# Edge one-hots of a graph kernel built by GpSimd per tile instead of by VectorE per four tiles

**Profile.** How to read it: one execution, slowest core, us unless ns; L and a number is a source line. 1 busy time by engine, 2 the same in 40 slices (tenths; PEclk the granted TensorE clock), 3 DMA queues, 4 the chain that set the end, 5 groups by cost and what they waited for, 6 DMA issues and landing times.

```text
span 1829.8 us, 22981 instructions
## 1 busy us (share of the span) xinstructions
PE 1593.3 (87%) x7110; PEld 879.4 (48%) x7111; DVE 920.3 (50%) x2224; ACT 501.2 (27%) x1607; POOL 521.8 (29%) x548
## 2 busy tenths in 40 slices
PE   5989999997697999999993396769699899999698
PEld 3534444445444646455552273624244455555455
DVE  8888888887644343443443035988732101011322
ACT  1134444447421414132230112511210211111233
POOL 5843333333332332222233721637500000000000
PEclk9999999998798999999996597679899999999899
DMA  7030101005424233232213472656525222210020
GB/s 307 6 102 20 57 24 59 24 8 131 121 56 129 63 88 79 59 105 56 70 47 93 117 259 70 176 145 185 166 69 189 69 75 69 97 53 28 8 62 18
DMA packets 132571, 162.74 MB, mean 89 GB/s; under 512 B 62041, under 2 KB 74601, under 8 KB 132114
## 3 DMA queue, kind: packets, MB, share of 16 engines
q1 hardware_dynamic: 105888, 116.45, 20.6%
q0 software_dynamic: 18752, 29.91, 6.3%
q10 hardware_dynamic: 7858, 15.44, 2.6%
HBM read 145.87 MB, written 15.88 MB: 88 GB/s over the span
## 4 chain that ended last, share of the span: by engine, by line
PE 64%; DMA 16%; DVE 12%; issue 5%; ACT 2%; POOL 1%; DVEq 0%; ACTq 0%; POOLq 0%; SPq 0%
PE psum L377 62%; DMA tab_sorted<-rec,pos 12%; DVE arena L2572 2%; DMA tab_w<-xT,pair 1%; DVE ring L1329 1%; DVE stats L468 1%; DMA ring<-tab_h,sd_t 1%; DVE ring L1264 1%; PE psum L1008 1%; DMA arena<-tab_h,sd_t 0%; PE psum L2231 0%; DMA arena<-tab_w 0%; DVE arena L1332 0%; DVE arena L1238 0%; DVE ring L1236 0%
## 5 line engine op out<-in xcount | busy, mean ns | idle before, releaser
L377 PE MATMUL psum<-arena 128*128 128x24 bf16 (+8 forms) x2026 | 324.0, 317 | 30.2 <-DVE arena L654 12.9
L377 PE MATMUL psum<-arena,ring 128*128 (+1 forms) x1504 | 327.3, 364 | 8.8 <-issue 6.3
L377 PE MATMUL psum<-xT,ring 128*128 128x384 f32 x928 | 318.6, 505 | 10.0 <-ACT ring L3006 4.2
L377 PE MATMUL psum<-ring,arena 128*128 128x512 f32 (+1 forms) x592 | 271.4, 605 | 8.7 <-DVE ring L654 3.9
L377 PEld LDWEIGHTS psum<-arena 128*128 128x128 bf16 (+5 forms) x2026 | 198.6, 149 | 162.0 <-issue 74.1
L377 PE MATMUL psum<-ring,xT 128*128 128x512 f32 x552 | 251.1, 607 | 2.5 <-DMA bc<-in_wide 1.4
L377 PEld LDWEIGHTS psum<-xT,ring 128*128 128x128 f32 x928 | 182.1, 198 | 140.2 <-issue 29.1
L377 PEld LDWEIGHTS psum<-arena,ring 128*128 128x128 bf16 (+1 forms) x1504 | 140.2, 115 | 127.4 <-issue 28.4
L1059 ACT ACTIVATE ring<-ring 128x128 f32<-128x128 f32 x416 | 123.3, 298 | 179.8 <-DVE ring L1329 179.8
L2114 POOL DMA_INDIRECT tab_sorted<-rec,pos x104 | 100.0, 961 | 237.2 <-DMA tab_sorted<-rec,pos 224.6
L377 PEld LDWEIGHTS psum<-ring,arena 128*128 128x128 f32 (+1 forms) x592 | 102.6, 187 | 135.3 <-issue 134.2
(11 more groups left out here) (455 smaller groups left out, 1600.1 us busy)
## 6 DMA issues: line engine op xcount, KB each, us to landing
ring<-in_L_ffn_w SPq DMA_DIRECT2D x22, 1024.0 KB, 8.0
ring<-in_L_gnn_m_w SPq DMA_DIRECT2D x8, 1024.0 KB, 5.9
ring<-in_L_ffn_expert_weights SPq DMA_DIRECT2D x8, 1024.0 KB, 5.3
ring<-tab_key ACTq DMA_DIRECT2D x24, 256.0 KB, 3.2
ring<-in_L_gnn_Wv SPq DMA_DIRECT2D x5, 1024.0 KB, 5.1
tab_w<-xn SPq DMA_DIRECT2D x6, 768.0 KB, 15.1
ring<-in_L_gnn_Ww SPq DMA_DIRECT2D x4, 1024.0 KB, 17.3
ring<-in_L_gnn_wq SPq DMA_DIRECT2D x4, 1024.0 KB, 5.6
```

The source lines that it names most:

```text
L377: return nc.tensor.matmul(o, a, b, start=start, stop=stop)
```

**Starting point.**

| what | value |
|---|---|
| time, median of 3 | 1833.54 us |
| profiled execution: its own time / its span | 1831.71 us / 1829.8 us |
| busy over the span | PE 87%, DVE 50%, ACT 27%, POOL 29% |
| L1329, VectorE, first pass over a tile's PSUM | x104, 127.2 us, mean 1223 ns |
| L1337, VectorE, sum over half of the heads | x104, 70.3 us, mean 676 ns |
| L1152, GpSimd, scatter to tab_w | x104, busy 107.7 us, idle before 199.9 us (160.8 of it until an earlier scatter had landed) |
| 120 to 390 us of the span | PE busy 260.39 us, DVE 236.39, ACT 117.42, POOL 91.74; granted clock 1.00 |

**Reference program.**

```python
# one score per edge and head, from a GATv2-like pair of projections
u = xn @ Ww_src ; v = xn @ Ww_dst + bw        # (384, 8 heads * 128)
score[e, h] = leaky_relu(u[src[e], h] + v[dst[e], h]) @ Wa + ba
w[src[e], dst[e], h] = score[e, h]            # a table of 384*384 pairs, masked where no edge is
# softmax over the table, then a weighted sum of xn @ Wv + bv
```

**Patch.** GpSimd builds `edge_is` with two operations per tile (one for each end of the edges), six tiles ahead, in the loop that issues the scatters. VectorE builds it once, for the first four tiles. TensorE waits for it at every tile.

```diff
+        HOT_AHEAD = UN - 2                      # 6
@@ TensorE, edge loop
-                    if k == 0:
-                        pe.wait_ge(hote_made, 2 * i + j + 1)
+                    pe.wait_ge(hote_made, T + 1)
@@ GpSimd
+            def hot_edges(T):
+                j, k = T // TB % 2, T % TB
+                for s_ in range(2):
+                    last = nc.gpsimd.tensor_scalar(edge_is[:, j, k, s_, :], iota[:, 0:P], key_rq[:, s_, T:T + 1], None, ALU.is_equal)
+                last.then_inc(hote_made, 1)
+
+            pool.wait_ge(hote_made, TB)
+            for T in range(TB, HOT_AHEAD):
+                hot_edges(T)
             for q in range(ST):
                 pool.wait_ge(w_ready, q + 1)
+                if q + HOT_AHEAD < ST:
+                    hot_edges(q + HOT_AHEAD)
                 if 1 <= q <= ST - TB:
                     pool.wait_ge(w_landed, 16 * q)
                 nc.gpsimd.indirect_dma_start(tab_w, ...)
@@ VectorE
             def hot_keys(g, j):
                 V.tensor_scalar(node_is[:, j]..., keyb[:, j, :], node_id[:, 0:1], None,
                                 ALU.is_equal).then_inc(hot_made, 1)
-                V.tensor_tensor(edge_is[:, j]..., iota_b..., key_rq_b..., ALU.is_equal).then_inc(hote_made, 1)
+
+            def first_hot_edges():
+                V.tensor_tensor(edge_is[:, 0]..., iota_b..., key_rq_b[:, 0:2 * TB]...,
+                                ALU.is_equal).then_inc(hote_made, TB)
@@
             hot_keys(0, 0)
+            first_hot_edges()
```

More of the change, by code:

```diff
@@ L1237, in hot_keys @@
                                 ALU.is_equal).then_inc(hot_made, 1)
-                V.tensor_tensor(edge_is[:, j].rearrange("p t s n -> p (t s) n"), iota_b[:].unsqueeze(1).broadcast_to([P, 2 * TB, P]),
-                                key_rq_b[:, bass.ds(2 * TB * g, 2 * TB)].unsqueeze(2).broadcast_to([P, 2 * TB, P]),
-                                ALU.is_equal).then_inc(hote_made, 1)
+            def first_hot_edges():
+                V.tensor_tensor(edge_is[:, 0].rearrange("p t s n -> p (t s) n"), iota_b[:].unsqueeze(1).broadcast_to([P, 2 * TB, P]),
+                                key_rq_b[:, 0:2 * TB].unsqueeze(2).broadcast_to([P, 2 * TB, P]),
+                                ALU.is_equal).then_inc(hote_made, TB)
             def tile_chunks():
```

**Predicted.** The prediction took GpSimd's chain of scatters, 2.83 us per tile, to bound the stage. 9 us saved less 3.6 at the start less 1 for stretched issues gave about 4 us gained: 1829.5 us, range 1824.5 to 1836.

**After the run.** About level: a run takes 0.38% less time than it did.

The change makes the kernel faster: 1824.92 us (median of 9, 1820.10 to 1826.41) against 1830.67 us (median of 9, 1826.84 to 1836.79) for the kernel before. The ratio is 0.9962, with a 95% interval of 0.9948 to 0.9976, so 0.38% or 7.0 us of 1830.67 by the ratio. The profiled execution took 1826.41 us, its span is 1824.3 us (1829.8 before).

The account below looks back on a forecast made before the run.

Parts of the forecast that it names:

- GpSimd's chain of scatters ends the stage: Edge loop: GpSimd's scatters, each waiting for the last to land, set the stage's end at 2.83 us per tile.
- 2.83 us per tile remain: Edge loop after the change: each scatter still takes 0.96 us of issue plus 1.87 us of waiting until it has landed.
- The pace of the loop: Edge loop: TensorE alone needs 2.78 us per tile, so the loop then runs a little ahead of the scatters.
- VectorE's operation costs about 9 us: Edge loop: VectorE's one-hot operation, once in four tiles, stretches scatter issues and delays scores; the change takes those 9 us away.
- Little of TensorE's gain reaches the end: End of the edge loop: TensorE's faster loop helps little, because the scatters keep 2.83 us per tile.
- GpSimd's two operations per tile hide in its waits: Steady edge loop: two added operations of 0.60 us each lie inside the 1.87 us landing wait and cost nothing.
- three times 1.2 us at the start: Start of the edge loop: tiles 4, 5 and 6 are built ahead of scatter 0, costing 3.6 us.
- The 1 us that the sum had: Edge loop: VectorE's remaining one-hot operation may still stretch some scatter issues, 1 us in all.
- What follows hangs on the last scatter: Behind the edge loop: what follows moves with the last scatter, so the about 4 us gained carry through.
- The strongest opposite case: Edge loop: GpSimd's operations, slowed by VectorE, outgrow its idle time; 0.1 us per tile gives 10 us, about 1840 us.

**Why the prediction was right in its direction and too small.**

The main cause of the outcome: GpSimd leaves the edge loop 13.2 us earlier (its first scatter behind it starts at 411.13 instead of 424.36 us), and GpSimd's chain of indirect scatters is what ends the first 1020 us of the program. That chain is shown to be the bound: with two scatters underway instead of one behind the loop, and the edge loop left as it is, the kernel after fell to a ratio of 0.9769 (0.9752 to 0.9787), and TensorE's wait at the end of the stretch from 47.0 to 12.9 us. That its earlier start shortens the program is shown too, but only in part: with GpSimd held back behind the loop, so that it started 22.7 us later than in the kernel after, the ratio rose from 0.9962 to 1.0010 (0.9992 to 1.0029), by about 8.8 us. At that rate 13.2 us would make 5 of the 7.0 us (an estimate from these two ratios; their intervals leave 2.5 us either way).

The prediction forecast 1829.5 us, about 4 us of gain; measured were 1824.92 us and a ratio of 0.9962 (0.9948 to 0.9976), 7.0 us. Two errors stand against each other in it. The gain at the end of the edge loop was 13.2 us, three times what it had, and only about half of that reached the end, where it had all of it. That the forecast is only 3 us off is in part luck. Point by point:

- That GpSimd's chain of scatters ends the stage, and not the arithmetic of the loop: right. TensorE stood idle for 48.7 us at 1036 us in the kernel before, and starting its transposes after the softmax 4.1 us earlier than in the kernel after brought nothing that shows (ratio 0.9971, 0.9952 to 0.9991).
- "2.83 us per tile remain", 0.96 us of issue and 1.87 us until the landing: this is the step that failed. The 1.87 us were taken as fixed, as if all of it were the transfer. But the chain of waits of the kernel before splits them: a landing 2.09 us after the start of the issue, and then 0.70 us in which GpSimd waits for nothing that the profile shows. With two operations between, the next scatter starts 0.17 us behind them, and late scatters follow each other after 2.48 us. The pace of the loop was misread as well. 2.78 us is the step between two tiles in a row; over eight tiles it is 2.87 (22.94 us). So the loop does not run ahead of the scatters, the scatters follow the loop: at 2.48 us against 2.87 they have nearly 0.4 us per tile to catch up what a late landing costs, where 2.83 would leave 0.04. A hundred of them took 286.9 us instead of 302.0, where the prediction had about 294 (302 less 9, and 1 for stretched issues).
- VectorE's operation costs about 9 us: right in kind, the size was never measured by itself. It stretched 18 issues in the loop (up to 1.47 us instead of 0.96) and held the loop up. With half of it away the hundred scatters took 296.6 us, 5.5 less, and eight tiles took 22.96 instead of 23.48 us, as fast as after the change (22.94).
- "Little of TensorE's gain reaches the end": wrong, by the same step. Of the 13.2 us, 6.0 are the earlier end of the loop (407.43 against 413.47 us) and 7.2 the shorter trail of scatters behind it (3.7 us against 10.9). It takes both halves of the change. With VectorE's work halved and none given to GpSimd the loop was left only 4.9 us earlier, since the scatters kept their 2.83 us (ratio 0.9988, 0.9966 to 1.0010). With GpSimd's work added alone it was left 0.45 us later (ratio 1.0028, 1.0005 to 1.0051). In that last kernel two things act at once: the loop kept its slower pace, and VectorE's operation stretched GpSimd's. No run tells them apart.
- GpSimd's two operations per tile hide in its waits, but cost three times 1.2 us at the start: right in the work, 3.51 us for the first six operations, but the start moved less. The first scatter started 1.1 us later (116.98 against 115.90), since the last scatter ahead of the loop had been issued 2.3 us earlier (112.31 against 114.64). That is no luck of one trace: in the four other traces with the same edge loop it was issued 1.6 to 2.9 us earlier, and the first scatter of the loop started 0.5 to 1.9 us later. Why is not shown. With GpSimd's work added and VectorE's kept the whole cost came, 4.1 us. The 1 us that the sum had for issues stretched by VectorE's smaller operation does not show in the hundred scatters, which follow the loop.
- What follows hangs on the last scatter "and moves with it": right on what it hangs on, wrong on the size. Of the 13.2 us 7.4 were left at the last sorted scatter (1011.76 against 1019.17) and 5.5 in the span. The chain from the loop to that scatter took 600.6 instead of 594.8 us: 2.1 us less in the record scatters, 3.9 more between them and the sorted ones, 4.0 more in the sorted ones. Holding GpSimd back by 22.7 us cost only about 8.8 us, which also says that part of an earlier or later start is taken back. With 11.4 us the ratio was 0.9980 (0.9952 to 1.0007), too wide to tell.

The strongest opposite case was GpSimd's operations slowed by VectorE and outgrowing the waits, 0.1 us more per tile. It did not come with the change, which takes VectorE's big operation away: a pair took 1.20 us where nothing disturbed it, and all of them 122.1 us. It did come where that operation was kept beside GpSimd's work: 133.4 us for the same operations, 0.11 us more per tile, and a kernel 5.1 us slower than before (ratio 1.0028).

What stays open: why the chain behind the loop takes 591 to 607 us from kernel to kernel. The traces show late landings beside other transfers (below), but each length is of one execution, and whether an earlier start always meets more of them was not tried.

**What to carry to other kernels.**

Read the idle time of an engine that waits for its own DMAs in two parts, up to the landing and from the landing to the next issue; here other work in between shortened the second, so that a chain of small scatters got a shorter period (2.48 instead of 2.83 us) when the engine got more to do. An engine that is a third busy can still set the end: look for the place where the busiest engine stands idle longest (here 48.7 us) and follow who lets it go. Then change the pace of that chain alone, before small operations are moved about in front of it: here one constant brought about 35 us on top of the 7.0 us of the change.

**What the runs showed of the hardware.**

A scatter of 128 short rows lands 2.09 us after its issue starts where nothing delays it. In the chain of waits of the kernel before, in the edge loop and behind it (start, us, what):

```profile
400.31 2.08 DMA tab_w<-xT,pair
402.40 0.02 issue
402.42 0.02 POOLq L1151
402.44 0.70 issue
403.14 2.09 DMA tab_w<-xT,pair
```

```profile
1002.62 2.09 DMA tab_sorted<-rec,pos
1004.70 0.27 issue
1004.97 2.11 DMA tab_sorted<-rec,pos
```

The page DMA: Bandwidth & Descriptors of the Trainium skill (section Anatomy of one DMA — SWDGE (gpsimd) path) puts the fixed cost of such a DMA at about 2.0 us, most of it the receipt of the write. The trace's 2.09 us agree with the sum; how they divide no run here shows. From the landing to the next issue GpSimd took 0.74 us in the edge loop, where two waits stand ahead of the scatter, and 0.27 us behind it, where there is one; behind the end of two operations of its own it took 0.17 us. What makes the difference was not tried.

Loads on other queues delay a scatter. In the kernel after, ScalarE issues a load of 256 KB right behind a scatter, and the next scatter, which waits for the first, starts at 332.98 us, 3.97 us behind it instead of 2.48 (timeline of GpSimd and ScalarE's queue):

```profile
329.01 1.05 POOL L1163 DMA_INDIRECT tab_w<-xT,pair  x1 [0.17 <-issue]
...
329.16 0.34 ACTq L877 DMA_DIRECT2D ring<-tab_key  x1
...
332.98 1.05 POOL L1163 DMA_INDIRECT tab_w<-xT,pair  x1 [1.67 <-DMA tab_w<-xT,pair]
```

By the same page of the Trainium skill (section Issuing engines are not separate DMA queues) transfers of all issuing engines interleave on the same 16 DMA engines; this row agrees. It is no single case: of the hundred steps from one scatter to the next in that loop 17 took over 3.15 us, and in each of them, or up to 0.7 us ahead of it, ScalarE or SyncE issued a load. The two longest, 6.08 and 6.74 us, stand right behind SyncE's two loads of 1.5 MB of the table (at 210.60 and 305.03 us). The two longest of the kernel before, 6.79 and 6.39 us, stand behind the same loads.

VectorE's comparison of two tiles in SBUF (128x1024 bf16) slowed GpSimd, both in making descriptors (1.43 us instead of 0.96) and in its own comparisons (1.71 us instead of 1.21). For the descriptors it went with which of the two began first. In the kernel before, all 18 issues of the loop that took 1.19 to 1.47 us began while that operation ran, and what they took more is what was left of it, less about 0.1 us. With GpSimd's work added alone VectorE's operation began inside an issue 19 times: 17 of these issues kept their 1.05 us though it ran beside them for 0.4 to 0.7 us, and the two that it ran beside for 1.0 us took 1.14 and 1.24. The page SBUF — State Buffer of the Trainium skill (section Who interferes with whom) says that a VectorE instruction with two SBUF inputs contends with a GpSimd instruction that reads SBUF; the second pair of numbers agrees.
